# A graph network's node pass and its five attention layers: row-major products, and a layer's last step in two halves

**Trace summary.** How to read it: one execution, slowest core, us unless ns; L and a number is a source line. 1 busy time by engine, 2 the same in 40 slices (tenths; PEclk the granted TensorE clock), 3 DMA queues, 4 the chain that set the end, 5 groups by cost and what they waited for, 6 DMA issues and landing times. The chain is left out here.

```text
span 6131.3 us, 101785 instructions
## 1 busy us (share of the span) xinstructions
PE 4734.0 (77%) x27939; PEld 3957.0 (65%) x27939; DVE 4167.2 (68%) x16079; ACT 3476.4 (57%) x9517; POOL 2989.1 (49%) x2871
## 2 busy tenths in 40 slices
PE   4788888889986968858858958775995757758555
PEld 3566666667766958858848847643774746646455
DVE  4566677667875857858858858686676747747654
ACT  1666677667765847737737737643772325646400
POOL 1555555555566635535445345223552356455266
PEclk6999999999997979979979979855997778989855
DMA  2898876555544635525535435387663447745322
GB/s 71 148 175 180 185 185 188 183 179 193 195 161 110 145 75 121 130 65 130 124 71 132 110 85 132 86 247 216 136 138 91 138 118 205 203 95 113 60 86 79
DMA packets 1111139, 841.10 MB, mean 137 GB/s; under 512 B 210522, under 2 KB 1063102, under 8 KB 1110256
## 3 DMA queue, kind: packets, MB, share of 16 engines
q1 hardware_dynamic: 1030276, 706.02, 44.1%
q0 software_dynamic: 77040, 128.08, 10.2%
q10 hardware_dynamic: 3264, 0.50, 0.1%
HBM read 390.57 MB, written 448.11 MB: 137 GB/s over the span
## 5 line engine op out<-in xcount | busy, mean ns | idle before, releaser
L747 POOL DMA_INDIRECT gat_G<-table,k_src_row x980 | 977.4, 997 | 705.5 <-PE gat_psE L1525 484.4
L1318 DVE SCALAR_TENSOR_TENSOR gat_Gw<-gat_own,gat_al,gat_Gw 128x128 f32<-128x128 f32 x1960 | 555.7, 340 | 347.7 <-ACT gat_Gw L1442 300.4
L1524 PE MATMUL gat_psG<-gat_ends_at,gat_Gw 128*128 128x128 f32 x3920 | 625.5, 283 | 122.7 <-issue 68.6
L451 POOL TENSOR_TENSOR nodes_rstd<-nodes_var,k_half 128x14 f32<-128x14 f32 x138 | 360.6, 2613 | 563.7 <-DVE nodes_var L511 557.1
L1442 ACT ACTIVATE gat_Gw<-gat_G,gat_al 128x128 f32<-128x128 f32 x1960 | 613.6, 392 | 25.5 <-issue 19.7
L1524 PEld LDWEIGHTS gat_psG<-gat_ends_at,gat_Gw 128*128 128x128 f32 x3920 | 529.0, 196 | 141.6 <-issue 117.0
L1536 PE MATMUL gat_psZ<-gat_aggT,t_gat_wh 128*128 128x256 f32 x1960 | 512.7, 385 | 1.6 <-ACT gat_hT L1457 1.6
L1450 ACT ACTIVATE gat_aggT<-gat_psG 128x512 f32<-128x512 f32 x490 | 287.4, 586 | 295.3 <-PE gat_psE L1525 204.1
L1525 PE MATMUL gat_psE<-gat_ends_at,gat_wex 128*128 128x128 f32 x1960 | 386.1, 279 | 0.0
L672 ACT ACTIVATE nodes_rows<-nodes_psR 128x396 f32<-128x396 f32 x528 | 267.2, 506 | 174.3 <-PE nodes_psR L592 143.2
L1536 PEld LDWEIGHTS gat_psZ<-gat_aggT,t_gat_wh 128*128 128x128 f32 x1960 | 339.6, 194 | 30.1 <-issue 2.6
(11 more groups left out here) (649 smaller groups left out, 14116.3 us busy)
## 6 DMA issues: line engine op xcount, KB each, us to landing
table<-nodes_rows SPq DMA_DIRECT2D x660, 198.0 KB
table<-nodes_n SPq DMA_DIRECT2D x396, 192.0 KB
gat_own<-table SPq DMA_DIRECT2D x490, 132.0 KB
table<-gat_rows SPq DMA_DIRECT2D x392, 132.0 KB
nodes_x<-in_x SPq DMA_DIRECT2D x132, 192.0 KB
out<-nodes_x_out SPq DMA_DIRECT2D x132, 192.0 KB
gat_ex<-in_ex_pad SPq DMA_DIRECT2D x70, 336.0 KB
gat_G<-table,k_src_row POOLq DMA_INDIRECT x980
```

The costliest lines, as they stand in the source:

```text
L451: eng.tensor_tensor(rstd[:, k % 3, :], var[:, k % 3, :], K.half[:, 0:M], ALU.pow).then_inc(s.pow, 1)
L747: eng.indirect_dma_start(to, None, table, bass.IndirectOffsetOnAxis(ap=index, axis=0)).then_inc(sem, 16)
L1318: ins = eng.scalar_tensor_tensor(Gw[:, i % RS, t, h, :], own[:, i % RO, t, 0:D], al[:, g % 2, 1, a:a + 1], Gw[:, i % RS, t, h, :], ALU.mul ...
L1524: eng.matmul(o[:, h * P:(h + 1) * P], Gw[:, i % RS, t, h, :], ends_at[:, i % RS, t, :], start=True, stop=True)
```

**Old kernel.**

| | before |
|---|---|
| time, median of 3 runs | 6128.16 us (6122.28 to 6143.27) |
| the profiled execution: its own time / its span | 6133.09 us / 6131.3 us |
| busy share: TensorE, VectorE, ScalarE, GpSimd | 77%, 68%, 57%, 49% |
| one layer to the next (start of the gat_hTx instruction, 2245.7 first, 3975.9 fifth) | 432.6 us |
| node pass, 300 to 800 us: busy TensorE / VectorE / ScalarE / GpSimd, DMA share | 434.91 / 337.98 / 344.58 / 289.25 us, 0.87 |
| node pass, 1600 to 1770 us: the same | 164.68 / 141.60 / 130.45 / 91.06 us, 0.58 |
| fourth layer's end, 3520 to 3575 us: the same | 19.64 / 21.32 / 4.10 / 15.76 us, 0.22 |
| GpSimd's pow in the node pass (138 instructions) | mean 2613 ns, 563.7 us idle before them |

**Task.**

```python
def _gat_layer(x, src, dst, edge_attr_full, W, att, b, ew, eb):
    edge_emb = edge_attr_full @ ew.T + eb
    xw = x @ W
    xj = xw[src].reshape(-1, H, D) + edge_emb.reshape(-1, H, D)
    xi = xw[dst].reshape(-1, H, D)
    alpha = leaky_relu(sum(xi * att_i) + sum(xj * att_j), 0.2)
    alpha = softmax of alpha over the edges of each dst (and a loop at each node)
    return segment_sum(xj * alpha, dst).mean(over heads) + b
...
h = relu(layernorm(x)); x = x + five GAT layers of h (relu between them)
h = relu(layernorm(x)); x = x + typed attention of h
h = relu(layernorm(x)); x = x + gelu(graph convolution of h + gcn_b)
h = relu(layernorm(x)); x = x + second typed attention of h
```

**Patch.** In `node_pass` the fifth GAT product and the graph convolution's product are computed row-major (rows as the stationary operand), so that neither is transposed back. Their biases, which ScalarE added by partition, are now added as rows: GpSimd adds the GAT bias to `x` (`xb`), VectorE adds `gcn_b` to the product (`z6`). Gelu follows ScalarE's last relu of the iteration.

In `gat_layer` the scores that need no gathered row (`own_scores`) are a function of their own, done ahead for group 0. ScalarE weighs four pairs ahead in another order. The joining of runs that cross tiles starts in the last group: its statistics stand in iterations NP-3, NP-1 and NP, its tiles are two halves (0 to 127, 128 to 195), the first half transposed in iteration NP-6, and ScalarE does the weighing of carried rows that VectorE did.

```diff
 # node_pass, GpSimd, each block
+eng.tensor_tensor(xb[:, b % XB, :, :], x[:, b % XB, :, :], spread(last_b[:, :], 1, T), ALU.add).then_inc(s.xb, 1)
 # node_pass, VectorE
-eng.tensor_tensor(xs[:, b % SB, :, :], wide(psB), xs[:, b % SB, :, :], ALU.add).then_inc(s.x3, 1)
+eng.tensor_tensor(xs[:, b % SB, :, :], g6[:, :, :], xs[:, b % SB, :, :], ALU.add).then_inc(s.x3, 1)
-eng.tensor_tensor(x1[:, b % 2, :, :], wide(psX), x[:, b % XB, :, :], ALU.add).then_inc(s.x1, 1)
+eng.tensor_tensor(x1[:, b % 2, :, :], wide(psX), xb[:, b % XB, :, :], ALU.add).then_inc(s.x1, 1)
+eng.tensor_tensor(z6[:, :, :], wide(psB), spread(gcn_b[:, :], 1, T), ALU.add).then_inc(s.z6, 1)
 # node_pass, TensorE
-turn(psX, lambda t: zT[:, t * P:(t + 1) * P]).then_inc(s.back_x, 1)
-eng.matmul(psZ[:, 0:W], K.gat_wm[:, r, :], h[:, :], start=True, stop=True).then_inc(s.mixed, 1)
+if r < L - 1:
+    eng.matmul(psZ[:, 0:W], K.gat_wm[:, r, :], h[:, :], start=True, stop=True).then_inc(s.mixed, 1)
+else:
+    for t in range(T):
+        mm = eng.matmul(psX[:, t * D:(t + 1) * D], h[:, t * P:(t + 1) * P], K.gat_wm[:, r, :], start=True, stop=True)
-eng.matmul(psB[:, 0:W], K.gcn_w[:, :], hT6[:, :], start=True, stop=True).then_inc(s.gcn, 1)
+for t in range(T):
+    mm = eng.matmul(psB[:, t * D:(t + 1) * D], hT6[:, t * P:(t + 1) * P], K.gcn_w[:, :], start=True, stop=True)
-turn(psB, lambda t: gT[:, t * P:(t + 1) * P]).then_inc(s.back_g, 1)
 # node_pass, ScalarE
-eng.activation(zT[:, :], psZ[:, 0:W], ACT.Identity, bias=K.gat_bias[:, r:r + 1]).then_inc(s.zT, 1)
-eng.activation(gT[:, :], psB[:, 0:W], ACT.Gelu, bias=K.by_feature[:, 0:1]).then_inc(s.gelu, 1)
 ...
 eng.activation(hTs[:, 0:w], psS[:, 0:w], ACT.Relu).then_inc(s.hTs, 1)
+eng.activation(g6[:, :, :], z6[:, :, :], ACT.Gelu).then_inc(s.gelu, 1)
 # gat_layer, VectorE
+own_scores(0)
+eng.sem_inc(s.own_scored, 1)
 source_scores(0)
 scores(0)
 ...
+    if i == NP - 3:
+        eng.wait_ge(s.pie_turned, 1)
+        eng.tensor_copy(pr[:, 0, :, :, :].rearrange("p e h d -> p (e h d)"), psT[:, :]).then_inc(s.pr, 1)
+        runs_top()
+    if i == NP - 1:
+        runs_sums()
     if i == NP:
-        runs_top()
-    if i == NP + 1:
-        runs_sums()
-    if i == NP + 2:
         runs_weights()
 # gat_layer, ScalarE
+def carried(n, m):
+    for h in range(H):
+        ins = eng.activation(comb[0:m, n, h, :], K.ox[0:m, n, 0:D], ACT.Copy, scale=wc[0:m, n, 2, h:h + 1])
+    ins.then_inc(s.ox_weighed, 1)
+    for h in range(H):
+        ins = eng.activation(cw[0:m, n, h, :], K.carry_tm[0:m, n, :], ACT.Copy, scale=wc[0:m, n, 1, h:h + 1])
+    ins.then_inc(s.cw, 1)
 exp(0)
-for i in range(3):
+for i in range(4):
     weigh(i)
 ...
-    if i + 2 < NP and k == 5:
-        weigh(i + 2)
-    if i + 3 < NP and k != 4:
-        weigh(i + 3)
+    for ahead in {3: (), 4: (), 5: (2, 3), 6: (3, 4)}.get(k, (4,)):
+        if i + ahead < NP:
+            weigh(i + ahead)
 # gat_layer, TensorE: first half's sums, then the second's, over fewer columns
+    o = psT[:, h * C:(h + 1) * C]
+    eng.matmul(o, pr[:, 0, 1, h, :], cw[:, 0, h, :], start=(h == 0), stop=False)
+    eng.matmul(o[:, 0:P], comb[:, 0, h, :], K.ident[:, :], start=False, stop=False)
 ...
+eng.wait_ge(s.comb, 2)
+    o = psT[:, h * C + P:(h + 1) * C]
+    eng.matmul(o, pr[0:m, 1, 1, h, :], cw[0:m, 1, h, P:C], start=False, stop=False)
 ...
```

More of the change, by code:

```diff
@@ L345, in node_pass @@
         shift = A.sb("shift", [P, 3, M])
-        hT0, hTa, hTb, zT = (A.sb(m, [P, W]) for m in ("hT0", "hTa", "hTb", "zT"))
-        hT6, gT, hT7 = (A.sb(m, [P, W]) for m in ("hT6", "gT", "hT7"))
+        hT0, hTa, hTb = (A.sb(m, [P, W]) for m in ("hT0", "hTa", "hTb"))
+        hT6, hT7 = (A.sb(m, [P, W]) for m in ("hT6", "hT7"))
+        z6, g6 = A.sb("z6", [P, T, D]), A.sb("g6", [P, T, D])
+        xb = A.sb("xb", [P, XB, T, D])
+        last_b, gcn_b = A.sb("last_b", [P, D]), A.sb("gcn_b", [P, D])
+        bias_raw = A.sb("bias_raw", [P, 3, D])
         hTs = A.sb("hTs", [P, SC * P])
@@ L354, in node_pass @@
             "nA", "nB1", "nB2", "nC", "nS", "h5c", "x1", "x1b", "x2", "x3", "x3b", "finished",
-            "turnedA", "hT0", "scored0", "scores0_out", "mixed", "relu", "rowed", "rows_out", "zT", "back_x",
-            "turned2", "hT6", "gcn", "gelu", "back_g", "turned3", "hT7", "last",
+            "turnedA", "hT0", "scored0", "scores0_out", "mixed", "relu", "rowed", "rows_out", "mixed4",
+            "turned2", "hT6", "gcn", "z6", "gelu", "turned3", "hT7", "last", "raw_bias", "bias", "xb",
             "turnedS", "hTs", "scoredS", "scoresS_out", "dinv", "row_put", "row_got"))
@@ L393, in _ @@
                 with nc.allow_non_contiguous_dma(reason="bias"):
+                    for h in range(GAT_HEADS):
+                        eng.dma_start(bias_raw[:, h, :], I.gat_eb[L - 1:L, h * D:(h + 1) * D].broadcast_to([P, D])).then_inc(s.raw_bias, 16)
+                    eng.dma_start(bias_raw[:, 2, :], I.gat_b[L - 1:L, :].broadcast_to([P, D])).then_inc(s.raw_bias, 16)
+                    eng.dma_start(gcn_b[:, :], I.gcn_b.unsqueeze(0).broadcast_to([P, D])).then_inc(s.bias_in, 16)
                     eng.dma_start(cat_b[:, :], I.cat_b.unsqueeze(0).broadcast_to([P, D])).then_inc(s.bias_in, 16)
@@ L498, in _ @@
                 n_stats += stats_of_slots(0)
+                eng.wait_ge(s.raw_bias, 48)
+                eng.tensor_tensor(last_b[:, :], bias_raw[:, 0, :], bias_raw[:, 1, :], ALU.add).then_inc(s.bias, 1)
+                eng.wait_ge(s.bias, 1)
+                eng.scalar_tensor_tensor(last_b[:, :], last_b[:, :], 1.0 / GAT_HEADS, bias_raw[:, 2, :], ALU.mult, ALU.add).then_inc(s.bias, 1)
                 for k in range(LAST + 1):
@@ L578, in _ @@
                         n_stats += stats_of(k + 1, at_2, xs[:, b % SB, :, :], T)
+                    b = k - 4
+                    if is_block(b):
+                        if b == 0:
+                            eng.wait_ge(s.bias_in, 32)
+                        eng.wait_ge(s.gcn, b + 1)
+                        if b:
+                            eng.wait_ge(s.gelu, b)
+                        eng.tensor_tensor(z6[:, :, :], wide(psB), spread(gcn_b[:, :], 1, T), ALU.add).then_inc(s.z6, 1)
             @block.tensor
@@ L1207, in _ @@
                         load_own(i + RO - 1)
-                    if i < NP and k == 0 and g == NG - 1:
+                    if i == NP - 9:
                         store_ends()
@@ L1239, in source_scores, with own_scores @@
                                       G[:, j, :, D:D + H].rearrange("p t h -> p h t"), K.edge_sc[:, l, g, :, :], ALU.add).then_inc(s.sq, 1)
-                def scores(g):
+                def own_scores(g):
                     j = g % 2
@@ L1264, in scores @@
                     step(eng.scalar_tensor_tensor(lp[:, 0, :], vb[:, 0, :], c, vb[:, 1, :], ALU.add, ALU.add))
+                    step(eng.scalar_tensor_tensor(lp[:, 0, :], lp[:, 0, :], 0.2, lp[:, 0, :], ALU.mult, ALU.max))
+                def scores(g):
+                    j = g % 2
+                    m = mk[:, j, :, :]
+                    c = K.lane_c[:, l:l + 1]
+                    top = stat[:, j, 0, :]
+                    eng.wait_ge(s.scores_turned, g + 1)
+                    if g >= 1:
+                        own_scores(g)
+                    if g >= 2:
+                        eng.wait_ge(kept, g - 1)
                     step(eng.scalar_tensor_tensor(e[:, 0, :], psT[0:LN, 0:P], c, vb[:, 1, :], ALU.add, ALU.add))
-                    step(eng.scalar_tensor_tensor(lp[:, 0, :], lp[:, 0, :], 0.2, lp[:, 0, :], ALU.mult, ALU.max))
                     step(eng.scalar_tensor_tensor(e[:, 0, :], e[:, 0, :], 0.2, e[:, 0, :], ALU.mult, ALU.max))
@@ L1368, in _ @@
                 take_weights(0)
-                for i in range(NP + 6):
+                for i in range(NP + 1):
                     g, k = divmod(i, PG)
@@ L1391, in _ @@
                             take_weights(g + 1)
+                for i in range(NP + 1, NP + 4):
+                    pieces(i - 4)
+                    if not last:
+                        next_scores(i - 6)
                 eng.wait_ge(s.weights_turned, 1)
-                if l == 0:
-                    eng.wait_ge(s.ox_in, 32)
                 for n, (a, b) in enumerate(half):
[L1397 to L1413, removed]
@@ new lines, in _ @@
+                eng.wait_ge(s.ox_weighed, 2)
+                for h in range(H):
+                    step(eng.scalar_tensor_tensor(comb[0:m, 1, h, :], psG[1][0:m, h * D:(h + 1) * D], wc[0:m, 1, 0, h:h + 1],
+                                                  comb[0:m, 1, h, :], ALU.mult, ALU.add))
+                    step(eng.tensor_scalar(prE[0:m, 1, 0, h, :], prE[0:m, 1, 0, h, :], wc[0:m, 1, 0, h:h + 1], None, ALU.mult))
+                eng.sem_inc(s.comb, 1)
+                if not last:
+                    next_scores(NP - 2)
+                    next_scores(NP - 1)
@@ L1415, in _ @@
                 eng.wait_ge(s.summed, 1)
```

(128 more changed lines are left out.)

74 lines of the change are left out of this document (46 added, 28 removed).

**Predicted.** It took TensorE as nearly full in the node pass, waiting on ScalarE's chain to hT0, with unoverlapped layer ends and waits inside layers. 90 + 45 + 13 + 70 = 218 us gave about 5915, rounded to 5920 us, range 5830 to 6030.

**Outcome.** Run time went down by 3.2%.

| | before | after |
|---|---|---|
| time, median | 6135.06 us (6122.28 to 6143.27, 8 runs) | 5935.82 us (5927.03 to 5949.35, 8 runs) |
| ratio, 95% interval | | 0.968 [0.9666, 0.9693] |
| the profiled execution's span | 6131.3 us | 5924.1 us |
| node pass, first to last `nodes_x_out` | 1616.2 us | 1549.1 us |
| five layer ends, last aggregate to `gat_hTx` | 147.5 us | 75.5 us |

The last four rows are differences of starts in the two traces. So the 207 us between the spans are 67 in the node pass, 72 in the layer ends and 70 in the rest of the layers; the unchanged part behind them took 6 us more, and some 4 us went before the first block's end.

What follows compares the result with a forecast made beforehand.

Steps and rivals of the forecast that it cites:

- Node pass: In the node pass: dropping zT and transposes and moving gelu behind hT0 saves 0.7 us per block, 132 blocks, about 90 us.
- ScalarE's copy and gelu stand ahead of hT0: At each node-pass block's end: TensorE waits for hT0 behind ScalarE's gelu, zT and rows; the dropped zT takes 0.57 us.
- GpSimd's new add of the bias row would fall into idle time at no price: In the node pass: GpSimd takes one more add in its idle time, 563.7 us before 138 pow instructions.
- The rival named in the prediction: Node pass: GpSimd's add over 4 us slows VectorE, each of 132 blocks grows 2 us, about 6330 us; slower 0.04.
- The reason given for rounding up: First half of the node pass: DMA engines busy at 0.87 may give less, so about 5915 became 5920 us.
- Layer ends: At five layer ends: statistics moved earlier and halves overlapping VectorE with TensorE's sums save 9 us a layer, 45 in all.
- The overlap: Layer ends: about 7.5 us of statistics move into the last iterations; VectorE works on the second half while TensorE sums the first.
- Layer starts: At four layers' starts: own rows' scores are done while gathers run, about 3.4 us each, 13 in all.
- Group bounds: Inside layers: weighing one tile pair further ahead, none at the bound, saves some 14 us a layer, 70 in all; least certain.
- a third of two waits: Inside a layer: a third returns of TensorE's 24.7 us for turned weights and 13.5 us for aggregates at group bounds.

**Why the prediction held, and which of its terms were off.**

The prediction was right: 5920 us with a range of 5830 to 6030, and 5935.82 us measured, a ratio of 0.968 [0.9666, 0.9693]. That it came so near is partly luck: its sum came out because terms that were too large and too small cancelled.

**The main cause.** About three quarters of the gain lie in the attention layers: with the new node pass alone and the old layers the ratio was 0.9917 [0.9895, 0.9939], so the layers' part takes it from there to 0.968, by the two traces 142 us. Of the parts that were put back alone, the order in which ScalarE weighs the pairs is the largest: with the old order the ratio rose to 0.9813 [0.9789, 0.9837] and the layers grew by 76 us. ScalarE now weighs one pair further ahead, so that VectorE, which works on the weighed rows next, waits less for them (in the fourth layer 34.2 us instead of 53.0, and 56.0 with the old order put back), and so does TensorE ahead of an aggregate at a group's bound (3.7 us instead of 13.5, and 17.7 with the old order). The rest lies mainly in the layer ends.

**Node pass: 0.7 us for each of 132 blocks, 90 us, predicted; 37 to 64 us measured with the node pass changed alone, 67 us between the two traces.** The prediction held that ScalarE's copy and gelu stand ahead of hT0, the input of the next block's first product, for which TensorE waits. For the copy that is shown: with a copy put back in that place that nothing reads, the ratio rose to 0.9741 [0.9722, 0.976], blocks with gathers (700 to 1300 us) went from 12.3 to 12.9 us, and TensorE's wait for hT0 there from 16.7 to 35.3 us (32.0 before the change). Gelu's new place and the dropped transposes were not tried alone. The step that failed is that GpSimd's new add of the bias row would fall into idle time at no price. In the last third of the pass the add stretches VectorE's add beside it from 0.56 to 1.90 us, and blocks there went from 10.38 us before to 10.83 after. The rival named in the prediction, GpSimd's add slowing VectorE, was thus at work, but over a part of the blocks and by 0.5 us; the add takes 1.01 us, not over 4. Moving it to VectorE brought the late blocks to 10.32 us, but left those with gathers at 12.63, and the time did not change (0.968): there the stretching had cost VectorE 0.43 us a block on average, and the add itself takes 0.55. The reason given for rounding up, that the first half has its DMA engines busy and may give less, did not come true either: blocks from 210 to 700 us gained most, from 13.83 to 12.59 us.

**Layer ends: 9 us a layer, 45 us, predicted; 14.4 a layer, 72 us, measured between the traces.** The overlap held: in the fourth layer the statistics of runs now begin 12.4 us ahead of the last aggregate instead of 4.3, near the 7.5 us by which they were to move. The missing term is TensorE's clock. Before, TensorE idled 4.0 and 4.5 us in the fourth layer's end and made its sums at a granted clock of 0.53, near its 1.2 GHz level; after, they ran at 1.00, its 2.4 GHz level, and took 4.3 us instead of 8.4. Little of that is for fewer columns: 8.35 us of busy time at 0.53 would be, as an estimate, 4.4 us at full clock, and 4.2 were measured. Without the sums, the end is 9.5 us shorter, near the 9 predicted. The Trainium skill, "TensorE: Matmul & The Clock Gate", Part 1, describes these two levels, the lower one for an array that has been idle; the traces agree, with 0.50 behind the first wait and through the second. The prediction priced the wait alone and not what comes after it. With the statistics put back part of the way, so that they began 5 us later against the last aggregate, 4 us a layer came back in the ends, part of it from the clock (0.70 in the sums). The other 10 us are shared by the halves, the early transposes, ScalarE's help and the order of weighing (17 us in all five ends when it alone was put back); these shares were not measured apart.

**Layer starts: 3.4 us in each of four layers, 13 us, predicted.** Between the traces the first aggregate came about 9 us earlier in these layers, but that is no gain by itself: with the own scores back behind the gathers the layers grew by 11 us in all, since the loop made up most of a later start. The size was right for what it is worth at the end.

**Group bounds: 14 us a layer, 70 us, predicted; 76 us in the layers by putting the old weighing order back.** The prediction took a third of two waits, 24.7 us for the turned weights and 13.5 us ahead of aggregates. A third of their 38.2 us is 12.7 and not 14, and 11.9 went, nearly all of it from the second wait; the first stayed near 23 us. The total of 76 us came out near the 70 by another division than the predicted one: some 59 us in the loops of four layers and 17 us in the layer ends. The first layer's loop, where a group's scores are shorter and TensorE had no wait ahead of its aggregates, gained nothing (336.7 us before, 337.9 after). Between the two traces the loops of the other four are only 7 to 9 us shorter; the rest of the gain is that they now begin about 9 us earlier and do not lose this again, as they do with the old order, with which they took 364 us against 357 in the kernel before.

These parts were taken out one at a time and do not add up exactly; a lead that one gives is used by another.

**What to carry to other kernels.**

Where an engine waits at every turn of a loop for a producer that does next turn's work first, look at the producer's order before taking work away: ScalarE's weighing moved by one pair, with none at the group's bound, was worth 76 us by the traces, and the whole change of the node pass 67. Price a wait of TensorE together with the matmuls behind it, by rows at either clock level. And before giving an idle engine new work, look at what its neighbour does in that moment: idle time in the table does not show how the two slow each other.

**What the runs showed of the hardware.**

VectorE and GpSimd got in each other's way only in some pairings. GpSimd's add took 1.01 us throughout; VectorE's add of `h5c`, whose two inputs lie in SBUF, grew from 0.56 to 1.90 us beside it in all late blocks. From 700 to 1300 us 16 of the 49 adds of `hgt_ba`, two SBUF inputs as well, stood beside it and took 1.31 to 1.81 us; the others kept 0.54 us (mean 899 ns, 541 before). The eight adds of `h5c` that stood beside it took 0.82 to 1.38 us.

```profile
L596 DVE TENSOR_TENSOR nodes_xs<-nodes_x,k_hgt_ba 128x384 f32<-128x384 f32 x49 | 44.1, 899 | 0.0
L591 DVE TENSOR_TENSOR nodes_xs<-nodes_xs,nodes_h5c 128x384 f32<-128x384 f32 x49 | 30.8, 629 | 26.0 <-ACT nodes_h5c L732 13.0 <-issue 12.9
```

Whether an add that reads PSUM is spared these runs hardly show: that of `psX` (mean 550 ns) never stood beside GpSimd's add from 700 to 1300 or from 1440 to 1700 us, and that of `z6` only beside the last third of it, eight times, at 0.56 us. The Trainium skill, "GPSIMD Engine Reference", Key points, says that GpSimd shares its SBUF interfaces with VectorE and contends with VectorE instructions that have two SBUF inputs; the traces agree, with these numbers, for the adds that stood beside GpSimd's add. Beside GpSimd's pow of 2.61 us they show nothing of it: VectorE's add of the gelu result, two SBUF tensors too, kept 0.55 to 0.56 us there.

At the start of a layer something else holds the engines. In the fifth layer after the change TensorE's first aggregates (one per tile pair) began at 3402.86 us, yet ScalarE took the first two of them out of PSUM much later, for a reason that the profile does not name:

```profile
3413.49 0.60 ACT L1496 ACTIVATE gat_aggT<-gat_psG 128x512 f32<-128x512 f32 x1 [8.39 <-remote]
...
3424.16 0.60 ACT L1496 ACTIVATE gat_aggT<-gat_psG 128x512 f32<-128x512 f32 x1 [8.64 <-remote]
```

The second eviction stood 60 us behind the previous layer's `gat_hTx` in both kernels (3607.87 against 3547.6 before, 3424.16 against 3364.1 after), although the first aggregate came 9 us earlier; and at 59 to 60 us where the first aggregate came 5 to 7 us later again, with the own scores put back behind the gathers. What holds it was not tried and stays open.
